# Score matmuls with a contiguous moving operand, and the adjacency add cut in four

## The chip, the cores and the metric

One core of a Trainium2 chip runs the whole program. The metric is the device time of one execution in microseconds, as the median of several runs.

## The reference

Two graph layers over 4096 nodes with 256 features, all in float32:

```
x1  = layernorm(x + relu((adj @ x) @ W.T + b))
q, k, v = x1 @ Wq.T + bq, x1 @ Wk.T + bk, x1 @ Wv.T + bv
a   = q @ k.T / sqrt(256) + adj + adj
out = layernorm(x1 + softmax(a) @ v)
```

The score matrix `a` is 4096 x 4096, so the second layer is an attention over all nodes with `2 * adj` added before the softmax.

## The kernel before, in words

Every product is made of float32r parts: an operand is split into a high and a low part, and three matmuls (high by high, high by low, low by high) stand for one. The helper `three_passes` (L403) issues them at L405, L406 and L407.

The first layer (up to about 410 us) and the projections between the layers (to about 470 us) are not touched. The second layer works on 32 tiles of 128 query rows. A tile has 4 chunks of 1024 keys (`SC`, `SCW`). For each tile:

- TensorE, `score` (L540): a chunk fills one pair of PSUM banks, `s_pair[c % 2]`. For each of the 2 banks it runs 2 feature halves of three passes, so 12 matmuls of 512 columns a chunk. The moving operand is `x1T_split`, the stationary one `z_tile`. The columns of the moving operand are picked by a rearranged view: inside a chunk the keys lie in memory as (w, a, j) with w = 8, a = 4 and j = 32, and the matmul reads them as (a, w, j), half of the a's for each bank. So it reads runs of 32 elements, each 128 elements after the last. PSUM then holds the chunk in the order (a, w, j), which is the order of the adjacency columns and of `scores` (key order).
- VectorE, `add_adj` (L903): once the chunk's scores are there (`s_product`) and the adjacency chunk is loaded, one `tensor_tensor_reduce` over 1024 columns (L908) adds the two, writes `scores` and leaves the row maximum of the chunk in `row_max_of[:, c]`. In the profile that is one CUSTOM_DVE_ANT_0 and one DVE_READ_ACCUMULATOR2_ANT. It then raises `s_ready`, which lets TensorE reuse the banks and the SP queue reload the adjacency ring (2 buffers).
- VectorE, `whole_max` (L914): the maximum of the 4 chunk maxima, and from it `exp_bias` (L923).
- ScalarE, `exp` (L720): four exponentials of 1024 columns, in place in `scores`, with row sums.
- SP queue, `deal` (L356): four DMAs a chunk move the exponentials into `dealt`, so that VectorE can transpose 32 x 32 blocks.
- VectorE, `transpose_p` (L925): one STREAM_TRANSPOSE of 1024 columns a chunk into `pT`.
- ScalarE, `pT_hi_part` (L727): high parts, two of 512 columns a chunk. Then the low parts: one of 512 columns on GpSimd (`pT_lo`, L1110) and one on VectorE (`pT_lo`, L933, through the helper at L778).
- TensorE, `attend` (L563): 8 key blocks a chunk, each a matmul of 512 columns (L572) and one of 256 (L574), into `o_bank`.
- VectorE, `residual` and `residual_stats` (L945, L960), then GpSimd, `finish` (L1102), for the second layernorm and the store.

The order is written out by hand in one `step` function for each engine; waits on semaphores join them. For VectorE the step of tile t (L965) is: low part of chunk 3 of tile t-1; `add_adj` of chunk 0 of tile t+1; transpose and low part of chunk 0 of t; `add_adj` 1 of t+1; transpose 1; residual and statistics of tile t-1; low part 1; `add_adj` 2 of t+1; transpose 2; low part 2; `add_adj` 3 of t+1 and `whole_max` of t+1; `invert_sum`; transpose 3. TensorE's step (L586) puts one score chunk of t+1 ahead of each chunk of `attend`: score 0, attend(t-1, 2), score 1, attend(t-1, 3), the small sum matmul (L560), score 2, attend(t, 0), score 3, attend(t, 1). Engines run their own list in order, so an instruction that is late holds back everything behind it on its engine.

The helper's line L778 stands for every low part in the rows, and `s_pair` names both pairs of banks. The view of the moving operand in `score`:

```
lambda part: x1T_split[:, h, part, :].rearrange(
    "p (c w a j) -> p c a w j", c=SC, w=WC, a=QUADS, j=S
)[:, c, b * QUADS // 2:(b + 1) * QUADS // 2, :, :],
```

Of the kernel before, what the change touches and what calls it, by code (L numbers as in the profile page):

```python
# [32 lines left out]
N, D, P = 4096, 256, 128  # L33
TILES = N // P
HALVES = D // P
BANK = 512
# [5 lines left out]
SC = 4  # L42
SCW = N // SC
HC = N // BANK
S = 32
QUADS = P // S
AR = 2
AW = SCW // QUADS
WC = AW // S
PP = HC // SC  # L50
# [12 lines left out]
ALU = mybir.AluOpType  # L63
# [4 lines left out]
def two_layers(nc, xT, x, adjT, adj, w0T, wq, wk, wvT, b0, bq, bk, bv, eye, to_tile_in,  # L68
# [10 lines left out]
    def at(name, shape, dt, offset):  # L79
        return nc.alloc_sbuf_tensor_at(name, shape, dt, offset=offset)  # L80
# [3 lines left out]
    x1T_split = at("x1T_split", [P, HALVES, 2, N], F32R, R_X1T)  # L84
# [21 lines left out]
    scores = at("scores", [P, 2, N], F32, R_WORK)  # L106
    dealt = at("dealt", [P, DR, QUADS, AW], F32, R_WORK + 32 * KB)
    pT = at("pT", [P, CT, P], F32, R_WORK + 40 * KB)
    adj_ring = at("adj_ring", [P, AR, SCW], F32, R_WORK + 44 * KB)

    small = [R_SMALL]

    def little(name, shape, dt=F32):
        words = 1
        for n in shape[1:]:
            words *= n
        t = at(name, shape, dt, small[0])
        small[0] += (4 * words + 31) // 32 * 32
        return t
# [16 lines left out]
    newton_a = little("newton_a", [P, 1])  # L136
    half_var = little("half_var", [P, 1])
    rstd = little("rstd", [P, 1])
    row_max_of = little("row_max_of", [P, SC])
    chunk_max = little("chunk_max", [P, 1])  # L140
    row_max = little("row_max", [P, 1])
    exp_bias = little("exp_bias", [P, 2, 1])
# [4 lines left out]
    with ExitStack() as ctx:  # L147
# [3 lines left out]
        def sem(name):  # L151
            return ctx.enter_context(nc.semaphore(name))

        s_pair = [ctx.enter_context(nc.psum_tensor(f"s_pair{i}", [P, 2, BANK], F32)) for i in range(2)]
# [49 lines left out]
        z_loaded = [sem(f"z_loaded{i}") for i in range(2)]  # L204
        adj_loaded = [sem(f"adj_loaded{i}") for i in range(AR)]
        p_dealt = [sem(f"p_dealt{i}") for i in range(SC)]
        x1b_loaded = [sem(f"x1b_loaded{i}") for i in range(2)]
        s_product = sem("s_product")
        s_ready = sem("s_ready")
# [30 lines left out]
        def hold(engine, name, semaphore, value):  # L240
            engine.wait_ge(semaphore, value)
            engine.sem_inc(held[name], 1)

        def need(engine, semaphore, value):
            if not isinstance(value, int) or value > 0:
                engine.wait_ge(semaphore, value)
# [10 lines left out]
        def _(sp):  # L257
# [54 lines left out]
            def store_z(i, slot):  # L312

                g = 2 * i + slot
                hold(sp, "sync", zv_ready, 4 * g + HALVES)
                for k in range(GT):
                    sp.dma_start(z_dram[GT * g + k].rearrange("p s h n -> p (s h) n"),
                                 z_stage[:, slot].bitcast(F32).rearrange("p s h n -> p (s h) n")[:, :, k * P:(k + 1) * P]
                                 ).then_inc(z_stored[slot], 16)
# [9 lines left out]
            def load_adj(t, c):  # L329

                sp.dma_start(adj_ring[:, c % AR], adj[t][:, bass.ds(c * SCW, SCW)]
                             ).then_inc(adj_loaded[c % AR], 16)

# [12 lines left out]
            store_z(GROUPS // 2 - 1, 1)  # L346
            for c in range(AR, SC):
                sp.wait_ge(s_ready, c - AR + 1)
                load_adj(0, c)
# [6 lines left out]
            def deal(t, slot, c):  # L356
# [4 lines left out]
                for a in (0, 2, 1, 3):  # L361
                    sp.dma_start(dealt[a * S:(a + 1) * S, c % DR],
                                 scores[:, slot, c * SCW + a * AW:c * SCW + (a + 1) * AW]).then_inc(p_dealt[c], 16)

# [37 lines left out]
        def _(pe):  # L402
            def three_passes(bank, left, right, first, last):  # L403

                pe.matmul(bank, left(HI), right(HI), start=first, stop=False)  # L405
                pe.matmul(bank, left(HI), right(LO), start=False, stop=False)  # L406
                return pe.matmul(bank, left(LO), right(HI), start=False, stop=last)  # L407
# [132 lines left out]
            def score(i, slot, c):  # L540

                t = 2 * i + slot
                if c == 0:
                    pe.wait_ge(z_loaded[slot], 16 * (i + 1))
                need(pe, s_ready, SC * t + c - 1)
                for b in range(2):
                    for h in range(HALVES):
                        done = three_passes(s_bank[2 * (c % 2) + b],
                                            lambda part: z_tile[:, slot, part, h, :],
                                            lambda part: x1T_split[:, h, part, :].rearrange(  # L550
                                                "p (c w a j) -> p c a w j", c=SC, w=WC, a=QUADS, j=S
                                            )[:, c, b * QUADS // 2:(b + 1) * QUADS // 2, :, :],
                                            h == 0, h == HALVES - 1)
                done.then_inc(s_product, 1)

# [23 lines left out]
            for c in range(SC):  # L579
                score(0, 0, c)  # L580
# [5 lines left out]
            def step(i, slot, first=False, last=False):  # L586

                t = 2 * i + slot
                behind, ahead = (i - 1 + slot, 1 - slot), (i + slot, 1 - slot)
                if not last:  # L590
                    score(*ahead, 0)
                if first:
                    pe.wait_ge(zv_ready, 4 * (GROUPS - 1) + HALVES)
                    project_v(GROUPS // 2 - 1, 1, False, o_bank)
                else:
                    attend(*behind, 2)
                if not last:
                    score(*ahead, 1)
                if first:
                    pe.wait_ge(zv_ready, 4 * GROUPS)  # L600
                else:
                    attend(*behind, 3)
                move_sums(t, slot)
                if not last:
                    score(*ahead, 2)
                attend(i, slot, 0)
                if not last:
                    score(*ahead, 3)
                attend(i, slot, 1)
# [149 lines left out]
        def _(dve):  # L759
# [74 lines left out]
            for h in range(HALVES):  # L834
                dve.wait_ge(w_hi, h + 1)
                dve.scalar_tensor_tensor(out=w_split[:, 0, LO, h], in0=t_bank[h][:, 0:D], scalar=HALF_SCALE,
                                         in1=w_split[:, 0, HI, h].bitcast(F32),
                                         op0=ALU.mult, op1=ALU.subtract).then_inc(w_ready, 1)
# [64 lines left out]
            def add_adj(i, slot, c):  # L903

                t = 2 * i + slot
                dve.wait_ge(adj_loaded[c % AR], 16 * (SC // AR * t + c // AR + 1))
                hold(dve, "vector", s_product, SC * t + c + 1)
                dve.tensor_tensor_reduce(out=scores[:, slot, c * SCW:(c + 1) * SCW],  # L908
                                         in0=s_pair[c % 2].rearrange("p b n -> p (b n)"),
                                         in1=adj_ring[:, c % AR, :],  # L910
                                         scale=1.0, scalar=-3.0e38, op0=ALU.add, op1=ALU.max,
                                         accum_out=row_max_of[:, c:c + 1]).then_inc(s_ready, 1)

            def whole_max(t, slot):  # L914
                dve.wait_ge(s_ready, SC * (t + 1))
# [49 lines left out]
            def step(i, slot, first=False, last=False):  # L965

                t = 2 * i + slot
                behind, ahead = (i - 1 + slot, 1 - slot), (i + slot, 1 - slot)
                if not first:
                    pT_lo(t - 1, 3)  # L970
                if not last:
                    add_adj(*ahead, 0)
                if first:
                    for pair in range(2):
                        v_lo(GROUPS // 2 - 1, 1, pair, o_bank)
                transpose_p(t, 0)
                pT_lo(t, 0)
                if not last:
                    add_adj(*ahead, 1)
                transpose_p(t, 1)  # L980
                if not first:
                    residual(*behind)
                    residual_stats(*behind)
                pT_lo(t, 1)
                if not last:
                    add_adj(*ahead, 2)
                transpose_p(t, 2)
                pT_lo(t, 2)
                if not last:
                    add_adj(*ahead, 3)  # L990
                    whole_max(t + 1, 1 - slot)
                invert_sum(t, slot)
                transpose_p(t, 3)
# [27 lines left out]
            for k in range(NEWTON_STEPS):  # L1021
                dve.wait_ge(last_newton, 2 * k + 1)
                dve.scalar_tensor_tensor(out=newton_a[:, :], in0=r, scalar=half_var[:, :], in1=r,
                                         op0=ALU.mult, op1=ALU.mult).then_inc(last_newton, 1)
                dve.wait_ge(last_newton, 2 * k + 2)
                dve.scalar_tensor_tensor(out=rstd[:, :], in0=newton_a[:, :], scalar=1.5, in1=r,
                                         op0=ALU.add, op1=ALU.mult).then_inc(last_newton, 1)
# [168 lines left out]
```

## Time and profile before

| what | value |
|---|---|
| runs, us | 1218.45, 1215.74, 1219.79 (median 1218.45) |
| the profiled execution, us | 1215.99 |
| its span, first to last instruction, us | 1214.3 |
| mean granted TensorE clock | 0.991 |
| TensorE busy | 1180.9 us, 97% |
| TensorE weight loads busy | 1005.7 us, 83% |
| VectorE busy | 810.3 us, 67% |
| GpSimd busy | 599.9 us, 49% |
| ScalarE busy | 497.0 us, 41% |
| DMA | 249.33 MB, mean 205 GB/s |

A profile row gives the source line, the engine, the operation, the tiles written and read (written ahead of the arrow), their shapes and a count. Times in rows of a timeline are the start and the duration, and a bracket at the end is the idle time of the engine just ahead of the instruction, with what ended it. Durations of TensorE rows are modelled, as matmuls overlap each other; the distance from one start to the next is what they cost. A row of busy times gives the stretch and its length, then busy time and count of TensorE, its weight loads, VectorE, ScalarE and GpSimd, and last the granted clock, the DMA share and GB/s. A VectorE instruction also shows a tail that overlaps the next one.

### The profile page before, as it was taken

How to read it: one execution, taken by the hardware profiler on the slowest of the kernel's cores; microseconds unless marked ns; L12 is line 12 of the kernel's file. 1: busy time of each engine (PE TensorE's matmuls, PEld its weight loads, DVE VectorE, ACT ScalarE, POOL GpSimd, SP SyncE). 2: the span in 40 equal slices, each digit the busy share in tenths (PEclk: the TensorE clock that was granted, in tenths of full speed). 3: DMA queues.
4: the chain of work that ended last, by engine and by line, in shares of the span. 5: the costliest groups of instructions: out<-in, count | busy, mean ns of one | idle time of the engine just before them, and what ended most of it. 6: DMA issues, size and time to landing. Idle time of an engine off the chain costs nothing.

```text
span 1214.3 us, 22281 instructions
## 1 busy us (share of the span) xinstructions
PE 1180.9 (97%) x6266; PEld 1005.7 (83%) x6266; DVE 810.3 (67%) x1384; ACT 497.0 (41%) x741; POOL 599.9 (49%) x1086
## 2 busy tenths in 40 slices
PE   7999999999999998999999999999999999999985
PEld 7888888888888886888888888888888888888874
DVE  6666566566555684767767767767767767767654
ACT  6533333333432672343343343343343343343441
POOL 0277777777777520243444444444444444443443
PEclk9999999999999999999999999999999999999997
DMA  7666666666664587989888889888888889788872
GB/s 261 217 214 217 232 213 217 227 219 216 229 220 152 170 249 184 205 206 212 204 204 214 204 211 211 200 213 215 194 219 216 191 216 214 199 215 215 199 157 42
DMA packets 153000, 249.33 MB, mean 205 GB/s; under 512 B 16560, under 2 KB 111536, under 8 KB 152976
## 3 DMA queue, kind: packets, MB, share of 16 engines
q1 hardware_dynamic: 148416, 236.58, 73.5%
q0 software_dynamic: 4560, 12.46, 3.2%
q8 instruction: 12, 0.20, 0.1%
q14 instruction: 12, 0.10, 0.0%
HBM read 160.89 MB, written 20.97 MB: 150 GB/s over the span
## 4 chain that ended last, share of the span: by engine, by line
issue 35%; PE 35%; POOL 19%; DVE 4%; ACT 3%; DMA 2%; POOLq 2%; SPq 1%; ACTq 0%; DVEq 0%
PE o_bank L465 20%; PE o_bank L467 10%; POOL pT_split L1113 9%; POOL normed L1059 3%; POOL newton_a L1046 2%; POOL newton_a L1048 1%; POOL rstd L1054 1%; POOL newton_a L1051 1%; PE s_pair L405 1%; ACT z_raw L689 1%; PE s_pair L407 1%; DMA dealt<-scores 1%; PE s_pair L406 1%; DVE pT L929 1%; DVE scores L908 1%
## 5 line engine op out<-in xcount | busy, mean ns | idle before, releaser
L572 PE MATMUL o_bank<-rhs_split,pT_split 128*128 128x512 f32 x1024 | 367.2, 397 | 13.0 <-POOL pT_split L1113 7.8
L465 PE MATMUL o_bank<-rhs_split,a_split 128*128 128x512 f32 x1024 | 362.1, 399 | 0.0
L1113 POOL TENSOR_TENSOR pT_split<-pT,pT_split 128x512 fp32r<-128x512 f32 x128 | 165.7, 1294 | 380.1 <-ACT pT_split L730 379.2
L574 PE MATMUL o_bank<-rhs_split,pT_split 128*128 128x256 f32 x1024 | 289.3, 282 | 0.0
L467 PE MATMUL o_bank<-rhs_split,a_split 128*128 128x256 f32 x1024 | 287.6, 281 | 0.0
L730 ACT ACTIVATE pT_split<-pT 128x512 fp32r<-128x512 f32 x256 | 147.8, 625 | 328.5 <-DVE pT L929 318.2
L572 PEld LDWEIGHTS o_bank<-rhs_split,pT_split 128*128 128x128 f32 x1024 | 194.4, 190 | 59.8 <-POOL pT_split L1113 15.2
L465 PEld LDWEIGHTS o_bank<-rhs_split,a_split 128*128 128x128 f32 x1024 | 192.4, 188 | 47.8
L657 ACT ACTIVATE a_split<-a_raw 128x1024 fp32r<-128x1024 f32 x128 | 135.6, 1062 | 212.1 <-DMA a_raw<-in_adjT 166.9
L778 DVE TENSOR_TENSOR pT_split<-pT,pT_split 128x512 fp32r<-128x512 f32 x128 | 132.8, 1038 | 125.6 <-ACT pT_split L730 125.6
L929 DVE STREAM_TRANSPOSE pT<-dealt 128x1024 f32<-128x1024 f32 x128 | 158.9, 1242 | 76.0 <-DMA dealt<-scores 75.3
L405 PE MATMUL s_pair<-x1T_split,z_tile 128*128 128x512 f32 x512 | 207.5, 405 | 1.3 <-DVE row_max_of L908 1.2
L407 PE MATMUL s_pair<-x1T_split,z_tile 128*128 128x512 f32 x512 | 204.7, 400 | 0.0
L406 PE MATMUL s_pair<-x1T_split,z_tile 128*128 128x512 f32 x512 | 204.4, 399 | 0.0
L574 PEld LDWEIGHTS o_bank<-rhs_split,pT_split 128*128 128x128 f32 x1024 | 196.1, 191 | 5.6
L467 PEld LDWEIGHTS o_bank<-rhs_split,a_split 128*128 128x128 f32 x1024 | 193.4, 189 | 0.0
L724 ACT ACTIVATE scores<-scores,exp_bias 128x1024 f32<-128x1024 f32 x128 | 145.9, 1143 | 100.6 <-DVE exp_bias L923 100.6
L908 DVE CUSTOM_DVE_ANT_0 scores<-s_pair,adj_ring 128x1024 f32<-128x1024 f32 x128 | 155.5, 1215 | 8.5 <-DMA adj_ring<-in_adj 6.5
L778 DVE TENSOR_TENSOR a_split<-a_raw,a_split 128x1024 fp32r<-128x1024 f32 x128 | 148.5, 1220 | 2.4 <-ACT a_split L657 2.4
L407 PEld LDWEIGHTS s_pair<-x1T_split,z_tile 128*128 128x128 f32 x512 | 96.5, 188 | 24.7
L405 PEld LDWEIGHTS s_pair<-x1T_split,z_tile 128*128 128x128 f32 x512 | 96.7, 189 | 24.1 <-issue 1.8
L406 PEld LDWEIGHTS s_pair<-x1T_split,z_tile 128*128 128x128 f32 x512 | 96.9, 189 | 18.9
(107 smaller groups left out, 1070.7 us busy)
## 6 DMA issues: line engine op xcount, KB each, us to landing
a_raw<-in_adjT SPq DMA_DIRECT2D x128, 512.0 KB, 5.9
adj_ring<-in_adj SPq DMA_DIRECT2D x128, 512.0 KB, 5.2
dealt<-scores SPq DMA_DIRECT2D x512, 128.0 KB, 4.0
z_scratch<-z_stage SPq DMA_DIRECT2D x32, 256.0 KB, 3.2
z_tile<-z_scratch SPq DMA_DIRECT2D x32, 256.0 KB, 3.8
x_raw<-in_xT SPq DMA_DIRECT2D x8, 512.0 KB, 4.4
resid<-in_x SPq DMA_DIRECT2D x32, 128.0 KB, 2.3
x_scratch<-normed POOLq DMA_DIRECT2D x32, 128.0 KB, 2.1
```

The lines of the kernel that those rows point to most:

```text
L405: pe.matmul(bank, left(HI), right(HI), start=first, stop=False)
L406: pe.matmul(bank, left(HI), right(LO), start=False, stop=False)
L407: return pe.matmul(bank, left(LO), right(HI), start=False, stop=last)
L465: pe.matmul(o_bank[slot][:, :], a_split[:, slot, c, HI, cols], rhs_split[:, jt, :, :], start=(jt == 0), stop=False)
L467: done = pe.matmul(o_bank[slot][:, D:2 * D], a_split[:, slot, c, LO, cols], rhs_split[:, jt, HI, :], start=False, stop=(jt == TILES - 1))
L572: pe.matmul(o_bank[slot][:, :], pT_split[:, piece % 4, HI, k, :], rhs_split[:, jt, :, :], start=(jt == 0), stop=False)
L574: done = pe.matmul(o_bank[slot][:, D:2 * D], pT_split[:, piece % 4, LO, k, :], rhs_split[:, jt, HI, :], start=False, stop=(jt == TILES - 1))
L730: act.activation(pT_split[:, c % 4, HI], pT[:, c % PP * GT:(c % PP + 1) * GT], ACT.Copy).then_inc(pT_hi, 1)
L778: return dve.tensor_tensor(out, whole, hi.bitcast(F32), ALU.subtract)
L908: dve.tensor_tensor_reduce(out=scores[:, slot, c * SCW:(c + 1) * SCW], in0=s_pair[c % 2].rearrange("p b n -> p (b n)"), in1=adj_ring[:, c ...
L929: dve.transpose(pT[:, :, :].rearrange("p w (q i) -> p q w i", q=QUADS), dealt[:, c % DR].rearrange("p q (w i) -> p q w i", i=S)).then_inc( ...
L1113: pool.tensor_tensor(pT_split[:, PP * c % 4, LO], pT[:, 0:GT], pT_split[:, PP * c % 4, HI].bitcast(F32), ALU.subtract).then_inc(pT_lo_pool, 1)
```

## The change

The score matmuls read 512 neighbouring columns of `x1T_split` for each bank, so PSUM holds a chunk in memory order (b, w, a, j), b the bank with 4 of the w's in each. VectorE restores key order while it reads: four `tensor_tensor_reduce` of 256 columns a chunk, one for each a, and each reads 8 runs of 32 elements, 4 from either bank, 128 elements from run to run. They write 256 neighbouring columns of `scores` and read 256 neighbouring columns of the adjacency ring. Each leaves a maximum of its own, so `row_max_of` has 16 columns, and `whole_max` reduces 16 in place of 4. Only the last of the four raises `s_ready`. The waits ahead of them are those of before.

```diff
+SA = 4 * SC
...
-    row_max_of = little("row_max_of", [P, SC])
+    row_max_of = little("row_max_of", [P, SA])
...
                         done = three_passes(s_bank[2 * (c % 2) + b],
                                             lambda part: z_tile[:, slot, part, h, :],
-                                            lambda part: x1T_split[:, h, part, :].rearrange(
-                                                "p (c w a j) -> p c a w j", c=SC, w=WC, a=QUADS, j=S
-                                            )[:, c, b * QUADS // 2:(b + 1) * QUADS // 2, :, :],
+                                            lambda part: x1T_split[:, h, part, c * SCW + b * BANK:
+                                                                   c * SCW + (b + 1) * BANK],
                                             h == 0, h == HALVES - 1)
...
                 hold(dve, "vector", s_product, SC * t + c + 1)
-                dve.tensor_tensor_reduce(out=scores[:, slot, c * SCW:(c + 1) * SCW],
-                                         in0=s_pair[c % 2].rearrange("p b n -> p (b n)"),
-                                         in1=adj_ring[:, c % AR, :],
-                                         scale=1.0, scalar=-3.0e38, op0=ALU.add, op1=ALU.max,
-                                         accum_out=row_max_of[:, c:c + 1]).then_inc(s_ready, 1)
+                for a in range(QUADS):
+                    keys = slice(c * SCW + a * AW, c * SCW + (a + 1) * AW)
+                    done = dve.tensor_tensor_reduce(out=scores[:, slot, keys].rearrange("p (w j) -> p w j", j=S),
+                                                    in0=s_pair[c % 2].rearrange("p b (w a j) -> p a (b w) j",
+                                                                                a=QUADS, j=S)[:, a],
+                                                    in1=adj_ring[:, c % AR, a * AW:(a + 1) * AW]
+                                                    .rearrange("p (w j) -> p w j", j=S),
+                                                    scale=1.0, scalar=-3.0e38, op0=ALU.add, op1=ALU.max,
+                                                    accum_out=row_max_of[:, QUADS * c + a:QUADS * c + a + 1])
+                done.then_inc(s_ready, 1)
```

## Rows read from the trace of the kernel before

**Rows 1.** Busy time of each engine, steady second layer

```profile
505.82:1163.67 657.85, 657.61 (x3308) 551.45 (x3306) 465.84 (x815) 268.74 (x464) 282.64 (x522) 1.00 0.86 208
```

**Rows 2.** Waits, whole span: us in total, times, longest us

```profile
ACT scores L724 <- DVE exp_bias L923: 100.6, 31, 3.3
...
DVE pT L929 <- DMA dealt<-scores: 75.3, 34, 6.1
...
PE s_pair L405 <- DVE row_max_of L908: 1.2, 1, 1.2
```

**Rows 3.** VectorE over one tile: start, us, engine, line, operation, idle before

```profile
818.74 1.25 DVE L929 STREAM_TRANSPOSE pT<-dealt 128x1024 f32<-128x1024 f32 x1 [1.99 <-DMA dealt<-scores]
821.29 1.36 DVE L778 TENSOR_TENSOR pT_split<-pT,pT_split 128x512 fp32r<-128x512 f32 x1 [1.30 <-ACT pT_split L730]
822.57 1.21 DVE L908 CUSTOM_DVE_ANT_0 scores<-s_pair,adj_ring 128x1024 f32<-128x1024 f32 x1
823.71 0.07 DVE L908 DVE_READ_ACCUMULATOR2_ANT row_max_of<- 128x1 f32 x1
823.71 1.23 DVE L929 STREAM_TRANSPOSE pT<-dealt 128x1024 f32<-128x1024 f32 x1
824.88 0.43 DVE L952 SCALAR_TENSOR_TENSOR acc<-o_bank,inv_sum,resid 128x256 f32<-128x256 f32 x1
...
827.14 0.69 DVE L778 TENSOR_TENSOR pT_split<-pT,pT_split 128x512 fp32r<-128x512 f32 x1
827.75 1.22 DVE L908 CUSTOM_DVE_ANT_0 scores<-s_pair,adj_ring 128x1024 f32<-128x1024 f32 x1
...
832.72 1.21 DVE L908 CUSTOM_DVE_ANT_0 scores<-s_pair,adj_ring 128x1024 f32<-128x1024 f32 x1
...
834.46 0.16 DVE L923 TENSOR_TENSOR exp_bias<-c_all,row_max 128x1 f32<-128x1 f32 x1
834.54 0.15 DVE L941 TENSOR_REDUCE row_sum<-t_bank 128x1 f32<-128x4 f32 x1
...
838.00 1.22 DVE L908 CUSTOM_DVE_ANT_0 scores<-s_pair,adj_ring 128x1024 f32<-128x1024 f32 x1
...
841.23 1.25 DVE L929 STREAM_TRANSPOSE pT<-dealt 128x1024 f32<-128x1024 f32 x1 [2.01 <-DMA dealt<-scores]
```

**Rows 4.** ScalarE and the DMA queue between two of these rows

```profile
834.65 1.16 ACT L724 ACTIVATE scores<-scores,exp_bias 128x1024 f32<-128x1024 f32 x1 [3.26 <-DVE exp_bias L923]
...
836.00 2.51 SPq L362 DMA_DIRECT2D dealt<-scores  x4
```

**Rows 5.** VectorE: the same row in tiles 1 and 30

```profile
494.34 0.16 DVE L923 TENSOR_TENSOR exp_bias<-c_all,row_max 128x1 f32<-128x1 f32 x1
...
1150.57 0.16 DVE L923 TENSOR_TENSOR exp_bias<-c_all,row_max 128x1 f32<-128x1 f32 x1
```

**Rows 6.** TensorE in the same tile, and its late wait

```profile
823.87 0.39 PE L572 MATMUL o_bank<-rhs_split,pT_split 128*128 128x512 f32 x1
...
1185.23 0.47 PE L572 MATMUL o_bank<-rhs_split,pT_split 128*128 128x512 f32 x1 [0.52 <-DVE pT_split L778]
```

**Rows 7.** TensorE: first row of a score block, and the row after it

```profile
803.95 0.40 PE L405 MATMUL s_pair<-x1T_split,z_tile 128*128 128x512 f32 x1
...
806.78 0.39 PE L572 MATMUL o_bank<-rhs_split,pT_split 128*128 128x512 f32 x1
```

**Rows 8.** TensorE: the same operand read in one run, starts 2 and 12

```profile
428.47 0.40 PE L406 MATMUL s_pair<-x1T_split,w_split 128*128 128x512 f32 x1
...
430.78 0.39 PE L407 MATMUL s_pair<-x1T_split,w_split 128*128 128x512 f32 x1
```

**Rows 9.** Groups by line and shape: count, busy us, mean ns, idle

```profile
L689 ACT ACTIVATE z_raw<-s_pair,bz_col 128x512 f32<-128x512 f32 x14 | 16.6, 1187 | 15.4 <-PE s_pair L407 15.4
...
L817 DVE TENSOR_TENSOR acc<-o_bank,b_all 128x256 f32<-128x256 f32 x32 | 13.6, 425 | 121.1 <-PE o_bank L467 61.3 <-POOL normed L1059 59.8
...
L693 ACT ACTIVATE z_stage<-z_raw 128x512 fp32r<-128x512 f32 x16 | 10.1, 632 | 0.5
```

## The prediction

> **What bounds the kernel now.** I read the busy times first, then the waits, then one tile of VectorE's timeline, and last the same row many tiles apart. In the steady part of the second layer TensorE is busy 657.61 of 657.85 us [rows 1]. Read alone, that says the kernel is TensorE's, and whatever shortens a score matmul shortens the run. The list of waits says something else: ScalarE waits for `exp_bias` in tile after tile (31 times), and VectorE's transpose waits for the dealt exponentials [rows 2]. So the other engines wait for each other, and I followed that ring.
>
> Take the transpose of chunk 0 at 818.74. It is held by the deal DMAs. From there VectorE works in a row with no wait for TensorE [rows 3]: low part at 821.29, add 1 at 822.57, transpose 1 at 823.71, residual and statistics, low part 1 at 827.14, add 2 at 827.75, transpose 2, low part 2, add 3 at 832.72, `exp_bias` at 834.46. The waits between are for ScalarE's high parts, 1.30 us at 821.29, and those themselves wait for the transpose. Then the exponential starts at 834.65, the deal is issued at 836.00 [rows 4], and the transpose of the next tile starts at 841.23 [rows 3]. The ring closes: 841.23 - 818.74 = 22.49 us for this tile. Over 29 tiles `exp_bias` goes from 494.34 to 1150.57 [rows 5], so 22.63 us a tile.
>
> TensorE over the same 29 tiles takes 657.85 / 29 = 22.68 us a tile [rows 1]; both ends of that stretch are starts of an attend(t, 0). The two are equal to 0.05 us. In this tile TensorE starts attend(t, 0) at 823.87 [rows 6], about 1.2 us after VectorE's low part gives way to add 1 at 822.57 [rows 3]. That is all the cover there is, and it counts once. The last tile has no scores to make, so there TensorE catches up and waits for the ring, 0.52 us on VectorE's low part at 1185.23 [rows 6]. **The ring, not TensorE, sets the end.** Whatever is added to the ring is added to the time.
>
> **The contiguous operand.** A score block of 12 matmuls takes 806.78 - 803.95 = 2.83 us, 0.236 us each [rows 7]. The same lines with the same `x1T_split` as moving operand, read in one run in the projections, start 10 times between 428.47 and 430.78, 0.231 us each [rows 8]. So the runs of 32 cost some 5 ns a matmul: 0.06 us a block, 0.25 us a tile, 1536 x 0.005 = 8 us in all. It falls on TensorE, which is then at 22.4 us a tile and idle for the rest. Off the ring it is worth nothing. Only five score blocks of the start (tile 0, and chunk 0 of tile 1) have no ring ahead of them: 0.3 us.
>
> **The four adds.** The add of 1024 columns runs from 822.57 to the next start at 823.71, 1.14 us, and its accumulator read starts together with the transpose behind it, so the read has no time of its own there [rows 3]. Two more distances on VectorE give the fixed part. `exp_bias` to the next one-column instruction, with no wait between, is 0.08 us [rows 3]. The low part of 512 columns is 0.61 us (827.14 to 827.75) [rows 3]. From 512 to 1024 columns: 1.14 - 0.61 = 0.53 us, 1.035 ns a column, and 0.61 - 0.53 = 0.08 us fixed. So 256 columns take 0.265 + 0.077 = 0.342 us, and four take 1.37. The added time is 1.37 - 1.14 = 0.23 us a chunk.
>
> Its bounds. From below: a short add in place of a long one can't take less than its columns, so 0 is the lower end if all fixed time overlaps; nothing in the rows shows such an overlap. From above: each of the three further accumulator reads might take its displayed 0.08 us when another add stands behind it [rows 3], which gives 0.47; and the mean duration of a 256-column add from PSUM is 425 ns [rows 9], and with no overlap at all four are 1.70, which gives 0.56. I take 0.23, since the distances between starts are the nearest rows. Runs of 32 read from PSUM: ScalarE's pass at L689, whose views step by single elements on one side and by runs of 32 on the other, takes 1187 ns for 512 columns where the contiguous L693 takes 632 [rows 9]. That is a bound of a factor 1.88. But VectorE's transpose writes runs of 32 into `pT` at 1.17 us for 1024 columns (823.71 to 824.88) [rows 3], within 0.03 us of the contiguous add, so I take no price for the runs.
>
> The Trainium skill, in "Perfetto Trace Analysis", section "Optimizing Scalar/DVE Operations", gives a VectorE instruction an access cost of about 60 ns on SBUF and about 125 ns on PSUM. By that rule an add of 256 columns would take 0.267 + 0.125 = 0.392 us, four 1.57, a chunk 0.375 us more (against its own 1.19 for the long add), and the sum below would be an estimated +35 us. The trace's long add from PSUM has 0.08 fixed, so here they differ.
>
> **What lies on the ring.** Adds 1, 2 and 3 do. Add 0 doesn't: it starts at 838.00, ends at 839.14 by the same 1.14 us, and the transpose behind it waits 2.01 us for the deal [rows 3]; 0.23 more leaves 1.8. If that cover went, it would cost 0.23 a tile more. Tiles 1 to 31 have 3 adds each on the ring, 93. One more counts at the start: TensorE waits 1.20 us for an add before score 0 of tile 1 [rows 2], and the start of the ring hangs behind that. `whole_max` reduces 12 more columns, 0.0125 us a tile, 0.4 us. `s_ready` comes 0.23 us later a chunk; TensorE uses it two blocks on, over 2.5 us later, and the SP queue's adjacency loads come as much later as the adds that use them do. Behind the adds on VectorE stand the transposes and low parts, whose readers are ScalarE, GpSimd and TensorE; all move with the ring.
>
> The sum: 94 x 0.23 = 21.6, plus 0.4, less 0.3: **+21.7 us**. Against the profiled execution (1215.99 us; its span of 1214.3 leaves 1.7 around it) that is 1237.7. The median of the runs is 2.5 above that execution, so I predict 1240.
>
> **Rivals.** Chances in brackets.
>
> *Short adds are dearer* [0.17]. Some of the upper bound holds: an accumulator read ahead of another add costs its 0.08. Between 0.37 and 0.56 us a chunk, 94 times: +35 to +53, so 1253 to 1271; the middle is 1262. For: no row shows two such adds in a row. Against: the read ahead of a transpose is free.
>
> *TensorE sets the pace after all* [0.07]. The place is the ring of the waits: if the deal DMAs, whose landing takes 841.23 - 836.00 = 5.2 us, came back sooner as TensorE and the loads are less tight, and took up the adds, the ring would stay near TensorE's pace and the 0.25 us a tile would show. The ring would be at 22.63 + 0.70 = 23.33 and TensorE at 22.68 - 0.25 = 22.43, so it decides where the ring gains more than 0.9 us a tile elsewhere. The time would then be 1218.45 - 8 = 1210. For: TensorE's 657.61 of 657.85. Against: VectorE does not wait for TensorE in the tile [rows 3], and nothing in the change touches the deal. The Trainium skill, in "SBUF — State Buffer", section "Specifications (TRN2)", has the price in lines of 16 bytes, of which two accesses in a row should hit one. A run of 32 floats does that throughout, so by this page there is nothing to gain on TensorE and this rival would end at 1218; the trace differs, with 0.236 us a matmul [rows 7] against 0.231 [rows 8].
>
> *The waits absorb it* [0.04]. Slack in the ring that I read as fixed latency gives way by 0.7 us a tile: no change, 1218.
>
> *Runs of 32 from PSUM are slow* [0.04]. A factor 1.88 on 1.07 us of columns is 0.94 us, with the fixed part 1.17 a chunk: +110, so 1328. For: L689. Against: its element steps, which no view here has.
>
> **How the numbers follow.** The forecast has 0.68: 1232 to 1250 by itself (0.13 to 0.33 us a chunk, and some us for the deal's landing, which varies between tiles). To hold 8 in 10 the range takes in most of the dear adds and goes to 1266; below it ends at 1230. Left out are part of that rival and the other three. A measurement here can tell about 0.3%, 3.7 us, from no change. Faster: 0.07. Same: 0.04. Slower: 0.89.
>
> **What would show it.** Right: score blocks at 2.77 us; adds of 0.34 us from start to start, the four at 1.37; `exp_bias` to `exp_bias` 23.3 us a tile; TensorE, once without a wait, now waiting near 0.9 us a tile ahead of attend(t, 0) for a low part of VectorE or GpSimd; the wait of transpose 0 for the deal at 1.8 in place of 2.0. Wrong: starts of short adds 0.42 or more apart (dear reads), a row-long add of 0.5 us or more (slow runs), or a TensorE that still never waits with tiles of 22.4 us.

## The result and the profile after

| | before | after |
|---|---|---|
| median of 5 runs, us | 1218.22 | 1237.44 |
| lowest and highest, us | 1215.74, 1219.79 | 1234.63, 1238.36 |
| profiled execution, us | 1215.99 | 1234.63 |
| its span, us | 1214.3 | 1232.9 |

The ratio is 1.0165, with a 95% interval of 1.0144 to 1.0185: slower by 19.2 us between the medians, where 21.7 was forecast (1240, range 1230 to 1266).

The busy times of the same 29 tiles, from attend(t, 0) of tile 1 to that of tile 30 (columns as in [rows 1]):

```profile
501.77:1181.32 679.55, 662.62 (x3307) 549.57 (x3308) 493.13 (x1511) 268.40 (x464) 282.92 (x522) 1.00 0.86 201
```

The stretch is 679.55 us long, so 23.43 us a tile, and TensorE is busy 662.62 of it where it was busy throughout before [rows 1]. The waits of the whole span (total, times, longest):

```profile
ACT scores L724 <- DVE exp_bias L928: 108.1, 31, 3.5
...
DVE pT L934 <- DMA dealt<-scores: 70.1, 33, 6.1
...
PE o_bank L572 <- POOL pT_split L1118: 25.6, 31, 4.4
```

TensorE's matmuls now wait 31 times for a low part of GpSimd. The longest of these, 4.4 us, is near the end, where no scores are left to make; between 505 and 1150 us there are 27, 15.7 us in all or 0.6 each. ScalarE's wait and the deal's are near those of [rows 2]. The timeline of VectorE around an add of chunk 1, and `exp_bias` of tiles 1 and 30, answer to [rows 3] and [rows 5]:

```profile
828.14 1.37 DVE L778 TENSOR_TENSOR pT_split<-pT,pT_split 128x512 fp32r<-128x512 f32 x1 [1.30 <-ACT pT_split L730]
829.43 0.41 DVE L910 CUSTOM_DVE_ANT_0 scores<-s_pair,adj_ring 128x256 f32<-128x256 f32 x1
829.77 0.08 DVE L910 DVE_READ_ACCUMULATOR2_ANT row_max_of<- 128x1 f32 x1
829.77 0.41 DVE L910 CUSTOM_DVE_ANT_0 scores<-s_pair,adj_ring 128x256 f32<-128x256 f32 x1
...
830.12 0.41 DVE L910 CUSTOM_DVE_ANT_0 scores<-s_pair,adj_ring 128x256 f32<-128x256 f32 x1
...
830.46 0.41 DVE L910 CUSTOM_DVE_ANT_0 scores<-s_pair,adj_ring 128x256 f32<-128x256 f32 x1
830.81 0.08 DVE L910 DVE_READ_ACCUMULATOR2_ANT row_max_of<- 128x1 f32 x1
830.81 1.23 DVE L934 STREAM_TRANSPOSE pT<-dealt 128x1024 f32<-128x1024 f32 x1
```

```profile
490.31 0.16 DVE L928 TENSOR_TENSOR exp_bias<-c_all,row_max 128x1 f32<-128x1 f32 x1
...
1169.71 0.16 DVE L928 TENSOR_TENSOR exp_bias<-c_all,row_max 128x1 f32<-128x1 f32 x1
```

The four adds start 0.34 or 0.35 us apart, and the chunk takes 830.81 - 829.43 = 1.38 us in place of 1.14. Each accumulator read starts together with the instruction behind it, be that an add or the transpose. `exp_bias` goes 679.40 us in 29 tiles, 23.43 a tile, against 22.63: +0.80 a tile, where 0.70 was forecast.

The ring has three legs, and the rows of each tile tell them apart: on ScalarE from `exp_bias` to the issue of the deal, in the DMAs from there to the start of transpose 0, and on VectorE from there to the next `exp_bias`. Means of 29 tiles, us:

| kernel | to the deal's issue | to transpose 0 | to the next `exp_bias` | a tile |
|---|---|---|---|---|
| before | 1.53 | 5.38 | 15.71 | 22.63 |
| after | 1.53 | 5.48 | 16.42 | 23.43 |

VectorE's leg grew by 0.71, and three adds at 1.38 in place of 1.14 make 0.72. The other 0.10 is a later landing of the deal.

TensorE's timeline for one late attend(t, 0) and a score block without a wait:

```profile
824.31 0.50 PE L572 MATMUL o_bank<-rhs_split,pT_split 128*128 128x512 f32 x1 [0.80 <-POOL pT_split L1118]
...
833.04 0.40 PE L406 MATMUL s_pair<-x1T_split,z_tile 128*128 128x512 f32 x1
...
835.82 0.39 PE L572 MATMUL o_bank<-rhs_split,pT_split 128*128 128x512 f32 x1
```

The block takes 2.78 us, against 2.83 [rows 7].

29 tiles at 0.80 make 23.2 us, more than the 18.6 between the two spans. The difference lies ahead of the ring: `exp_bias` of tile 1 comes at 490.31 in place of 494.34. The first layer, untouched by the change, took 6.8 us less in this execution, which is a difference between executions (last section), and the start of the ring took part of it back: from `exp_bias` of tile 0 to that of tile 1 it is 29.04 us here and 26.98 before. With the same four adds and the strided operand it is 27.48, so most of that is not the adds; what it is stays open.

### The profile page after: what moved, and what is told of

It reads as the page before. It is cut to its first block, busy times and chain, and to the rows that moved or that the text cites. A ratio compares the mean times of both kernels' runs of the same rounds, so it can differ in the third digit from the quotient of the medians.

```text
span 1232.9 us, 23049 instructions
## 1 busy us (share of the span) xinstructions
PE 1178.2 (96%) x6266; PEld 1001.8 (81%) x6266; DVE 841.5 (68%) x2152; ACT 496.5 (40%) x741; POOL 600.6 (49%) x1086
## 4 chain that ended last, share of the span: by engine, by line
issue 36%; PE 32%; POOL 20%; DVE 3%; DMA 3%; ACT 2%; POOLq 2%; SPq 1%; ACTq 0%; DVEq 0%
PE o_bank L466 19%; PE o_bank L468 10%; POOL pT_split L1118 10%; POOL normed L1064 3%; POOL newton_a L1051 3%; POOL newton_a L1053 1%; POOL newton_a L1056 1%; POOL rstd L1059 1%; DMA x_raw<-in_xT 1%; ACT z_raw L689 1%; DMA dealt<-scores 1%; DVE scores L910 1%; DVE pT L934 1%; PE s_pair L406 1%; DMA to_tile<-in_to_tile 1%
## 5 line engine op out<-in xcount | busy, mean ns | idle before, releaser
L572 PE MATMUL o_bank<-rhs_split,pT_split 128*128 128x512 f32 x1024 | 374.4, 405 | 32.1 <-POOL pT_split L1118 25.6
L466 PE MATMUL o_bank<-rhs_split,a_split 128*128 128x512 f32 x1024 | 355.2, 391 | 0.0
L406 PE MATMUL s_pair<-x1T_split,z_tile 128*128 128x512 f32 x512 | 206.6, 404 | 2.2 <-DVE row_max_of L910 2.2
L408 PE MATMUL s_pair<-x1T_split,z_tile 128*128 128x512 f32 x512 | 202.1, 395 | 0.0
L407 PE MATMUL s_pair<-x1T_split,z_tile 128*128 128x512 f32 x512 | 201.2, 393 | 0.0
L910 DVE CUSTOM_DVE_ANT_0 scores<-s_pair,adj_ring 128x256 f32<-128x256 f32 x512 | 185.3, 416 | 8.7 <-DMA adj_ring<-in_adj 4.5
```

The source lines that it names most:

```text
L466: pe.matmul(o_bank[slot][:, :], a_split[:, slot, c, HI, cols], rhs_split[:, jt, :, :], start=(jt == 0), stop=False)
L572: pe.matmul(o_bank[slot][:, :], pT_split[:, piece % 4, HI, k, :], rhs_split[:, jt, :, :], start=(jt == 0), stop=False)
L910: done = dve.tensor_tensor_reduce(out=scores[:, slot, keys].rearrange("p (w j) -> p w j", j=S), in0=s_pair[c % 2].rearrange("p b (w a j) - ...
```

## The experiments

All times are medians beside runs of the kernel before on the same chip; ratios are to it, with 95% intervals.

| kernel | runs | median, us | ratio |
|---|---|---|---|
| contiguous operand alone | 11 | 1218.11 | 0.9998 (0.9982 to 1.0014) |
| four adds alone | 6 | 1237.86 | 1.0154 (1.0132 to 1.0176) |
| two adds | 12 | 1222.50 | 1.0050 (1.0029 to 1.0071) |
| eight adds | 4 | 1275.18 | 1.0487 (1.0446 to 1.0529) |
| only the add of chunk 0 in four | 12 | 1217.29 | 1.0006 (0.9988 to 1.0024) |
| only the add of chunk 2 in four | 7 | 1224.37 | 1.0069 (1.0043 to 1.0096) |
| before, two steps moved | 5 | 1212.46 | 0.9954 (0.9941 to 0.9967) |
| after, two steps moved | 5 | 1212.42 | 0.9948 (0.9935 to 0.9960) |
| contiguous operand, single add, moved | 12 | 1210.00 | 0.9944 (0.9926 to 0.9962) |
| strided operand, four adds, moved | 12 | 1213.56 | 0.9975 (0.9955 to 0.9995) |

### One part at a time

The contiguous operand alone:

```diff
-                                            lambda part: x1T_split[:, h, part, :].rearrange(
...
+                                            lambda part: x1T_split[:, h, part, c * SCW + b * BANK:
+                                                                   c * SCW + (b + 1) * BANK],
```

> The contiguous moving operand alone, with the single add of 1024 columns kept, so that each score gets the adjacency of another key (the output is not the reference's, the work is the same). Theory (the ring of VectorE, ScalarE and the deal sets the pace): score blocks fall from 2.83 to 2.77 us, but exp_bias still comes every 22.6 us; the time stays at the kernel before, 1217 to 1219 us. Rival (TensorE sets the pace): 0.25 us a tile comes back, 1210 us. Had the ring been a little shorter than TensorE's tile, something between.

Measured 1218.11 us, no change. `exp_bias` of tiles 1 and 30 in its timeline:

```profile
493.38 0.16 DVE L922 TENSOR_TENSOR exp_bias<-c_all,row_max 128x1 f32<-128x1 f32 x1
...
1152.66 0.16 DVE L922 TENSOR_TENSOR exp_bias<-c_all,row_max 128x1 f32<-128x1 f32 x1
```

659.28 us in 29 tiles, 22.73 a tile. The score blocks had become shorter, and nothing came of it. What they gave up shows as waits of TensorE's weight loads for a low part, between 505 and 1150 us (total, times, longest), in the kernel before and here:

```profile
PEld o_bank L572 <- POOL pT_split L1113: 1.4, 4, 0.7
...
PEld o_bank L571 <- POOL pT_split L1112: 7.6, 20, 1.0
```

TensorE's tile takes 22.73 us here too, though the same instructions take 22.56 when the ring is shorter (table further down); the 0.17 between them lies at attend(t, 0). So TensorE's busy 97% was not the bound. The time alone says less: its interval (2.2 us faster to 1.7 us slower) rules out the 8 us of the rival, but only just the 3 us that the operand turned out to be worth.

The four adds alone, each on neighbouring columns of PSUM:

```diff
-                dve.tensor_tensor_reduce(out=scores[:, slot, c * SCW:(c + 1) * SCW],
...
+                pieces = 4
+                wide = SCW // pieces
+                for a in range(pieces):
+                    keys = slice(c * SCW + a * wide, c * SCW + (a + 1) * wide)
+                    done = dve.tensor_tensor_reduce(out=scores[:, slot, keys],
+                                                    in0=s_pair[c % 2].rearrange("p b n -> p (b n)")[:, a * wide:(a + 1) * wide],
...
```

> The four adds of 256 columns alone, on neighbouring columns of PSUM, with the strided matmul kept. Theory: the same as the whole change, +19 to +22 us (1237 to 1240), four adds at 1.37 us, exp_bias every 23.4 us, and no difference between reading PSUM in runs of 32 and in one run. Rival (the runs of 32 cost part of it): clearly less than the whole change, by more than 4 us. Rival (TensorE paces and the change lost by something else): near 1218.

Measured 1237.86 us against 1237.44 for the whole change: the adds are all of it, and runs of 32 read from PSUM have no price that these runs can tell. VectorE's leg of the ring is 16.40 us here and 16.42 in the changed kernel.

### How much a piece costs

The same edit with `pieces = 2`, and with `pieces = 8`.

> The strided matmul kept, two adds of 512 columns a chunk on neighbouring columns. Theory (each further add costs its fixed 0.077 us, at the 94 places that lie on the ring): 2 x 0.61 = 1.22 in place of 1.14 us a chunk, 94 x 0.077 = +7 us, 1225 to 1227. Rival (a fixed loss from any split, as a lost overlap at the wait): near the +19 of four adds.

> The strided matmul kept, eight adds of 128 columns a chunk. Theory: 8 x (0.133 + 0.077) = 1.68 us a chunk, 0.54 more than one add, 94 times: +50 us, 1267 to 1272, exp_bias every 24.3 us. Rival (below some length an add and its accumulator read stop overlapping): more than 60.

Two adds: +0.50%, 6.1 us (3.5 to 8.6 by the interval), so the 7 us hold, though the median, 1222.50, is under the 1225 to 1227 that were named. Eight adds: 1275.18 us, +4.87%, 59 us, more than the 50 forecast. The adds themselves are as expected. Eight in a row on VectorE, first, last, and the transpose behind:

```profile
900.71 0.28 DVE L913 CUSTOM_DVE_ANT_0 scores<-s_pair,adj_ring 128x128 f32<-128x128 f32 x1
...
902.18 0.28 DVE L913 CUSTOM_DVE_ANT_0 scores<-s_pair,adj_ring 128x128 f32<-128x128 f32 x1
...
902.39 1.23 DVE L935 STREAM_TRANSPOSE pT<-dealt 128x1024 f32<-128x1024 f32 x1
```

902.39 - 900.71 = 1.68 us, 0.21 each. The legs of the ring, as in the table above:

| kernel | to the deal's issue | to transpose 0 | to the next `exp_bias` | a tile |
|---|---|---|---|---|
| contiguous operand alone | 1.53 | 5.49 | 15.71 | 22.73 |
| two adds | 1.54 | 5.48 | 15.96 | 22.98 |
| four adds alone | 1.53 | 5.47 | 16.40 | 23.41 |
| eight adds | 1.53 | 5.66 | 17.35 | 24.53 |

VectorE's leg grows by 0.25, 0.69 and 1.64 us, and three adds of two, four and eight pieces at 0.077 us for each further piece make 0.23, 0.69 and 1.62. The surplus of the eight adds is outside the leg: the deal lands 0.27 us later than in the kernel before, which over 31 tiles is 8 of the 9 us that are missing. With the single adds in all four places the leg was 5.38 us in one execution and 5.49 in another, so part of the 0.27 may be a difference between executions. Why the deal lands later with eight adds was not tried.

### Where the piece stands

Only one chunk's add in four, the others left whole:

```diff
+                pieces = 4 if c == 0 else 1
```

and the same with `c == 2`.

> Only the add of chunk 0 cut in four (0.23 us more a tile on VectorE); the strided matmul and the other adds kept. Theory (this add stands ahead of a transpose that waits 2 us for the deal, off the ring): no change, 1217 to 1220 us, and the transpose's wait falls from 2.0 to 1.8. Rival (VectorE's busy time is what counts): +7 us.

> Only the add of chunk 2 cut in four, the same work as in the kernel that cuts chunk 0. Theory (on the ring, and once in the start): 32 x 0.23 = +7 us, 1225 to 1227, and the wait for the deal stays 2.0. Rival (busy time counts, not the place): the same as cutting chunk 0.

Same work, 1217.29 and 1224.37 us. VectorE's leg is 15.71 us in the first, as before, and 15.95 in the second. So 0.23 us a tile on VectorE costs nothing where a wait for the deal stands behind it, and all of itself where none does. One detail missed. The waits of the first of the two, in the steady part from 505 to 1150 us (total, times, longest):

```profile
DVE pT L934 <- DMA dealt<-scores: 55.8, 28, 2.7
```

That is 1.99 us each, and not 1.8. The kernel before has 2.04 in the same stretch of its profiled execution and the contiguous operand alone 2.22, with the same adds; the landing moves by that much between executions, so two profiles compared as they are can't show 0.2. But the contiguous operand alone had its deals land as late (5.49 us from issue to transpose, 5.51 here), and beside it the wait is 0.23 shorter, which is the longer add.

### Taking the adds off the ring

If a ring of waits paces the kernel, a shorter ring must leave TensorE as the bound. Two steps are moved in VectorE's list, in the kernel before and in the changed one:

```diff
                 transpose_p(t, 0)
-                pT_lo(t, 0)
                 if not last:
                     add_adj(*ahead, 1)
+                pT_lo(t, 0)
                 transpose_p(t, 1)
...
                 transpose_p(t, 2)
-                pT_lo(t, 2)
                 if not last:
                     add_adj(*ahead, 3)
                     whole_max(t + 1, 1 - slot)
+                pT_lo(t, 2)
```

> The kernel before with two adds moved on VectorE: add 1 ahead of low part 0, so that it lies in the wait for ScalarE, and add 3 with the maximum ahead of low part 2. Theory: the ring loses 1.1 us at add 1 and about 2.5 us at add 3, falls to some 19 to 20 us, and TensorE alone paces at 22.6 us a tile; TensorE had no waits in the steady part, so little is gained there, 0 to 5 us at the end where it waited for the ring: 1213 to 1218 us. VectorE's idle time moves to waits for TensorE. Rival (order on VectorE does not matter): 1218 and the waits of before.

> The changed kernel with the same two moves. Theory: the ring, near 20 us even with four adds a chunk, no longer counts; TensorE paces with the short score blocks, 22.4 us a tile, so 8 us under the kernel of the moves alone: 1205 to 1211 us, and faster than both kernels. Rival (short adds cost time wherever they stand): still above 1225. Rival (TensorE's gain from the contiguous operand is not real): equal to the moves alone.

Both beat both kernels: 1212.46 and 1212.42 us. The first is half a microsecond under its forecast range, the second above its own. In the waits of the kernel before with the moves (505 to 1150 us) there is a row that its list did not have:

```profile
DVE scores L908 <- PE s_pair L407: 110.4, 57, 3.1
...
DVE pT L929 <- DMA dealt<-scores: 28.6, 32, 1.8
```

VectorE waits 57 times for TensorE's scores, 1.9 us each, and its wait for the deal fell from 2.0 to 0.9. The bound has changed hands, and four adds in place of one cost nothing then: the changed kernel falls from 1237.44 to 1212.42 us, by 25, from the place of two calls. Of the 6 us that the kernel before gains, the tiles account for 2 to 5: `exp_bias` comes every 22.57 us with the moves, and every 22.63 to 22.75 in the three kernels whose ring has the single adds in the old places. The rest was not followed.

But the 8 us of the contiguous operand did not come. Two more kernels fill the table of operand and adds, all with the moves:

> The two moved steps and the contiguous operand, with the single add of 1024 columns (so each score gets another key's adjacency; the output is not the reference's). In the kernels measured so far TensorE without any wait gained only 0.09 us a tile from the contiguous operand, as its attend blocks grew from 2.77 to 2.81 us. Theory (that growth comes with the contiguous operand, not with the four adds): attend blocks 2.81 us here too, 22.57 us a tile, 1209 to 1213 us, within 0.3% of the moves alone (1212.5). Rival (the four adds slow TensorE's attend): attend blocks 2.77, 22.4 us a tile, 1204 to 1206 us.

> The two moved steps and four adds of 256 columns, with the strided matmul. Theory (TensorE paces, the adds are off the bound): 22.66 us a tile as with the moves alone, 1212 to 1214 us. Rival (the adds cost time even here): 1216 or more. If the four adds slow TensorE's attend, its blocks read 2.81 in place of 2.77.

Means over some 110 blocks of each profile, from the distances of starts:

```
operand     adds  score block  attend block  tile (4 of each + 0.14)
strided     1     2.855        2.773         22.65
strided     4     2.856        2.773         22.66
contiguous  1     2.795        2.810         22.56
contiguous  4     2.795        2.810         22.56
```

The first starts of attend, score and attend blocks on TensorE, strided, one add:

```profile
801.97 0.39 PE L572 MATMUL o_bank<-rhs_split,pT_split 128*128 128x512 f32 x1
...
804.74 0.40 PE L405 MATMUL s_pair<-x1T_split,z_tile 128*128 128x512 f32 x1
...
807.57 0.39 PE L572 MATMUL o_bank<-rhs_split,pT_split 128*128 128x512 f32 x1
```

and contiguous, one add:

```profile
803.69 0.39 PE L571 MATMUL o_bank<-rhs_split,pT_split 128*128 128x512 f32 x1
...
806.50 0.40 PE L405 MATMUL s_pair<-x1T_split,z_tile 128*128 128x512 f32 x1
...
809.28 0.39 PE L571 MATMUL o_bank<-rhs_split,pT_split 128*128 128x512 f32 x1
```

2.77 and 2.83 us there, 2.81 and 2.78 here. The score blocks gain 0.06 us, as forecast, and the attend blocks, whose instructions are the same, lose 0.04 of it. In these four kernels the loss goes with the operand and not with the adds. What is left is 0.09 us a tile, 3 us in all, which the medians (1210.0 against 1212.5, 1212.4 against 1213.6) do not contradict and can't prove.

## Why the prediction was right

*What bounds the kernel.* Right. The ring of VectorE, ScalarE and the deal paced it, though TensorE showed 97% and both took 22.6 to 22.7 us a tile. The place of one split add (0 against 7 us) and the moved steps (VectorE waits for TensorE, and the adds cost nothing) each say so by themselves. The contiguous operand alone (no change) agrees, by its waits more than by its time. The two were close, though: TensorE needs 22.65 us a tile without a wait, so the ring had only to grow to be the whole bound, as it did here.

*The price of an add.* Right: 1.37 us forecast for four, 1.38 measured; 0.21 for 128 columns against 0.210. The accumulator read is free ahead of another add as well, so the rival of dear short adds falls. The Trainium skill's about 125 ns for an instruction on PSUM ("Perfetto Trace Analysis", "Optimizing Scalar/DVE Operations") does not fit these rows: the fixed part is 0.077 us here.

*Runs of 32.* Right to take no price: adds on neighbouring columns cost the same.

*The places on the ring.* Right: 94 x 0.23. VectorE's leg grew by 0.71 a tile where 0.70 was forecast. The ring grew by 0.80; the other 0.10 is the deal's landing, 5.48 us against 5.38, and it is inside what that differs by between executions of kernels with the single add (5.49 with the contiguous operand alone). The median moved 19.2 us and not 21.7; both are inside the interval (17.5 to 22.5 us).

*The step that missed.* "0.25 us a tile, 1536 x 0.005 = 8 us in all": the size was wrong. It is 0.06 us a score block as read, less 0.04 an attend block, so 0.09 a tile. The forecast had it on TensorE, off the ring, so nothing of the time hung on it. The rival in which TensorE paces was priced at 1210 with it; had it come true by this operand, it would have been some 3 us under the kernel before and not 8. The score block without a wait was to be 2.77 and is 2.78.

*TensorE's wait.* Forecast near 0.9 us ahead of attend(t, 0). Right in sum: the tile is 23.43 us where TensorE without a wait takes 22.56, so 0.87 is lost. From start to start, 0.74 of it lies ahead of attend(t, 0), for GpSimd's low part, and 0.12 inside that attend block. Two misses cancel in it: the ring came out 0.10 longer than forecast and TensorE's tile 0.13 longer (22.56, not 22.43). The cover ahead of attend(t, 0) was read as about 1.2 us and is 823.87 - 822.57 = 1.30; nothing hung on it.

*The transpose's wait.* The sign of 1.8 us in place of 2.0 did not show: between 505 and 1150 us it is 1.95 (52.7 us in 27) against 2.04. The add took 0.24 of it and the later landing gave part back, as in the kernel with only the add of chunk 0 in four.

## What to carry to other kernels

An engine that is busy throughout need not be the bound: follow one step of the others round until it closes on itself, and compare the period with the busy engine's. If the closed path is as long as the busy engine's, a quicker engine gains nothing, and whatever is added to the path costs in full, while the same work beside a wait is free; a shorter path gains only until the busy engine paces, here 6 us. Cutting an instruction on such a path costs its fixed part (here 0.077 us) for each piece and each time round, so look first for a step that can stand inside a wait: two moved calls were worth more than the operand.

## What was not expected of the hardware

Matmuls of the same form took two paces. In the first layer, whose instructions no kernel here changes, the distance from one pair of matmuls (512 and 256 columns) to the next was 0.3467 us or 0.3533 us, the same from the first hundred pairs to the last of an execution. First and last of the 1024 in the kernel before:

```profile
36.12 0.48 PE L465 MATMUL o_bank<-rhs_split,a_split 128*128 128x512 f32 x1
...
398.55 0.40 PE L465 MATMUL o_bank<-rhs_split,a_split 128*128 128x512 f32 x1
```

and in the changed one:

```profile
35.75 0.48 PE L466 MATMUL o_bank<-rhs_split,a_split 128*128 128x512 f32 x1
...
391.35 0.40 PE L466 MATMUL o_bank<-rhs_split,a_split 128*128 128x512 f32 x1
```

362.43 and 355.60 us for 1023 distances, at a granted clock of 1.00 in both. Of the 12 profiles four had the shorter distance (the changed kernel, two adds, the moved steps on the kernel before, and the contiguous operand with the moved steps). It fits the spread of the runs: with two adds three of 12 came at 1216.9 to 1217.9 us and the other nine at 1222.0 to 1225.1, and of the 24 runs of the kernel before beside them four came at 1210.5 to 1211.7 and the other 20 at 1215.3 to 1219.3. What picks the pace was not found; a profile compared with another must have this taken out first.

The second is the attend block's 2.77 or 2.81 us with the operand of the block ahead of it. The distances inside it are uneven in the second case (0.232, 0.241 and 0.236 us for the 512-column matmuls, by place in the block) and even in the first (0.230). The attend blocks of the eight adds, with the strided operand, average 2.81 us as well, but without that pattern: they spread from 2.77 to 2.91. Whether the two paces of the first layer have the same cause stays open.
